# A node-degree histogram split as 64 low and 98 high columns instead of 128 and 49

## The edit

The sides swap their sizes and their makers. The low part is now 6 bits (64 columns) and is made for every group by VectorE as a one-hot; it is the stationary side. The high part has 98 values (100 columns) and is the moving side; it is made by VectorE (V), by GpSimd and ScalarE (G) or by ScalarE (S). Of the 98 groups 54 are V, 32 G and 12 S, where before 59 were V, 28 G and 11 S. GpSimd's ring has 4 buffers instead of 3. The steps now run over the moving columns, so VectorE turns them into differences of neighbouring columns with two operations at the end, and two products with halves of an identity lay the 64 x 98 counts out as 128 x 49. ScalarE's coverage sums, which stood after the last group, are made in the middle of its groups.

```diff
-HI_COLS = 50
-HI_RING = 6
-G_RING = 3
+LO_COLS = 64
+HI_COLS = 100
+LO_RING = 6
+G_RING = 4
 FIRST_TURNS = 'VVVSVVVSVVS' * 2
-LATER_TURNS = 'VGVGVVGVSVGVGVGV'
+LATER_TURNS = 'VGVG' + 'VGVGVGVSVGVG' * 6
...
@@ GpSimd, for each G group
                         nc.gpsimd.tensor_tensor(
-                            lo_hotp[:, i % G_RING, :, :].rearrange("p t (c two) -> p t c two", two=2),
-                            iota_half[:, :].rearrange("p (c two) -> p c two", two=2).unsqueeze(1)
-                            .to_broadcast([P, HT, P // 2, 2]),
-                            lo2[:, g * HT:(g + 1) * HT, :].unsqueeze(2).to_broadcast([P, HT, P // 2, 2]), ALU.subtract
-                        ).then_inc(s_lowp, 1)
+                            hi_hotp[:, i % G_RING, :, :].rearrange("p t (c two) -> p t c two", two=2),
+                            iota_half[:, 0:HI_COLS].rearrange("p (c two) -> p c two", two=2).unsqueeze(1)
+                            .to_broadcast([P, HT, HI_COLS // 2, 2]),
+                            hi2[:, g * HT:(g + 1) * HT, :].unsqueeze(2).to_broadcast([P, HT, HI_COLS // 2, 2]),
+                            ALU.subtract).then_inc(s_lowp, 1)
...
@@ VectorE, for each group
                         last = nc.vector.tensor_tensor(
-                            hi_hot1[:, g % HI_RING, :, :].rearrange("p t (c two) -> p t c two", two=2),
-                            iota_bps[:, 0:HI_COLS].rearrange("p (c two) -> p c two", two=2).unsqueeze(1)
-                            .to_broadcast([P, HT, HI_COLS // 2, 2]),
-                            hi2[:, at, :].unsqueeze(2).to_broadcast([P, HT, HI_COLS // 2, 2]), ALU.is_equal)
+                            lo_hot1[:, g % LO_RING, :, :].rearrange("p t (c two) -> p t c two", two=2),
+                            iota_bps[:, 0:LO_COLS].rearrange("p (c two) -> p c two", two=2).unsqueeze(1)
+                            .to_broadcast([P, HT, LO_COLS // 2, 2]),
+                            lo2[:, at, :].unsqueeze(2).to_broadcast([P, HT, LO_COLS // 2, 2]), ALU.is_equal)
                         if g in plain:
...
                             last = nc.vector.tensor_tensor(
-                                lo_hot1[:, i % 2, :, :].rearrange("p t (c two) -> p t c two", two=2),
-                                iota_bps[:, :].rearrange("p (c two) -> p c two", two=2).unsqueeze(1)
-                                .to_broadcast([P, HT, P // 2, 2]),
-                                lo2[:, at, :].unsqueeze(2).to_broadcast([P, HT, P // 2, 2]), ALU.is_equal)
+                                hi_hot1[:, i % 2, :, :].rearrange("p t (c two) -> p t c two", two=2),
+                                iota_bps[:, 0:HI_COLS].rearrange("p (c two) -> p c two", two=2).unsqueeze(1)
+                                .to_broadcast([P, HT, HI_COLS // 2, 2]),
+                                hi2[:, at, :].unsqueeze(2).to_broadcast([P, HT, HI_COLS // 2, 2]), ALU.is_equal)
...
@@ VectorE, after the last group
+                    dve.wait_ge(s_steps, 1)
+                    dve.wait_ge(s_stepsum, 1)
+                    link(nc.vector.tensor_tensor(step_sums[:, :], step_ps[0:LO_COLS, 1:2 * BLOCKS + 1], step_sums[:, :],
+                                                 ALU.subtract))
+                    nc.vector.scalar_tensor_tensor(out=counted[:, :], in0=step_sums[:, :], scalar=0.5,
+                                                   in1=hist_ps[0:LO_COLS, 0:2 * BLOCKS], op0=ALU.mult, op1=ALU.add
+                                                   ).then_inc(s_counted, 1)
                     dve.wait_ge(s_histall, 1)
-                    nc.vector.tensor_scalar(deg[:, :], hist_ps[:, 0:BLOCKS], 1.0, None, ALU.max).then_inc(s_deg, 1)
+                    nc.vector.tensor_scalar(deg[:, :], below_ps[:, 0:BLOCKS], 1.0, None, ALU.max).then_inc(s_deg, 1)
...
@@ ScalarE
                             for t in range(HT):
-                                last = nc.scalar.activation(lo_step[:, k % 2, t, :], iota_b[:, :], ACT.Sign,
-                                                            bias=half_lo[:, g * HT + t:g * HT + t + 1])
+                                last = nc.scalar.activation(hi_step[:, k % 2, t, :], iota_b[:, 0:HI_COLS], ACT.Sign,
+                                                            bias=half_hi[:, g * HT + t:g * HT + t + 1])
...
                     for i in range(len(stepped)):
+                        if i == len(stepped) // 2:
+                            coverage()
...
-                    act.wait_ge(s_tables, 1)
-                    act.wait_ge(s_limits, 1)
-                    nc.scalar.activation(offset[:, :], rel[:, 0:GROUPS * TILES, 0], ACT.Square, bias=limits[:, 0:1]
-                                         ).then_inc(s_square, 1)
-                    nc.scalar.activation(side[:, :], dst_f[:, 0:GROUPS * TILES], ACT.Sign, scale=-1.0,
-                                         bias=limits[:, 2:3], accum_out=met[:, 0:1]).then_inc(s_met, 1)
-                    act.wait_ge(s_square, 1)
-                    act.wait_ge(s_met, 1)
-                    nc.scalar.activation(side[:, :], offset[:, :], ACT.Sign, scale=-1.0, bias=limits[:, 1:2],
-                                         accum_out=met[:, 1:2]).then_inc(s_met, 1)
                     act.wait_ge(s_steps, 1)
-                    nc.scalar.copy(step_sums[:, :], step_ps[:, 0:BLOCKS]).then_inc(s_stepsum, 1)
+                    nc.scalar.copy(step_sums[:, :], step_ps[0:LO_COLS, 0:2 * BLOCKS]).then_inc(s_stepsum, 1)
...
@@ TensorE
                         for t in range(HT):
-                            last = nc.tensor.matmul(into[:, 0:HI_COLS], low[:, t, :], hi_hot1[:, g % HI_RING, t, :],
+                            last = nc.tensor.matmul(into[0:LO_COLS, 0:HI_COLS], lo_hot1[:, g % LO_RING, t, :], high[:, t, :],
                                                     start=False, stop=False)
...
-                    pe.wait_ge(s_stepsum, 1)
-                    pe.wait_ge(s_differ, 3)
-                    nc.tensor.matmul(hist_ps[:, 0:BLOCKS], differ[:, :], step_sums[:, :],
-                                     start=False, stop=True).then_inc(s_histall, 1)
+                    pe.wait_ge(s_counted, 1)
+                    pe.wait_ge(s_differ, 2)
+                    for k in range(2):
+                        last = nc.tensor.matmul(below_ps[:, 0:BLOCKS], halves[:, k, :], counted[:, k:2 * BLOCKS:2],
+                                                start=(k == 0), stop=(k == 1))
+                    last.then_inc(s_histall, 1)
```

More of the change, by code:

```diff
@@ L134, in build @@
         s_hist = sem("s_hist"); s_histall = sem("s_histall"); s_deg = sem("s_deg"); s_sqrt = sem("s_sqrt")
-        s_iotab = sem("s_iotab"); s_iotap = sem("s_iotap"); s_lowp = sem("s_lowp")
+        s_iotab = sem("s_iotab"); s_iotap = sem("s_iotap"); s_lowp = sem("s_lowp"); s_counted = sem("s_counted")
         s_rs = sem("s_rs")
@@ L154, in build @@
         src_i = sbt("src_i", [P, TT], I32)
-        half_lo = sbt("half_lo", [P, TT], F32)
+        half_hi = sbt("half_hi", [P, TT], F32)
         lo2 = sbt("lo2", [P, TT, 2], BF16)
@@ L204, in build @@
             zeros_b = sbh("zeros_b", [P, P], BF16)
-            differ = sbh("differ", [P, P], F32)
+            halves = sbh("halves", [LO_COLS, 2, P], F32)
             ident_b = sbh("ident_b", [P, P], F32)
[L207 to L211, removed]
+            step_sums = sbh("step_sums", [LO_COLS, 2 * BLOCKS], F32)
+            counted = sbh("counted", [LO_COLS, 2 * BLOCKS], F32)
+            hi_hot1 = sbh("hi_hot1", [P, 2, HT, HI_COLS], BF16)
+            hi_hotp = sbh("hi_hotp", [P, G_RING, HT, HI_COLS], BF16)
+            hi_step = sbh("hi_step", [P, 2, HT, HI_COLS], BF16)
+            lo_hot1 = sbh("lo_hot1", [P, LO_RING, HT, LO_COLS], BF16)
             hist.close()
@@ L278, in _ @@
                     nc.gpsimd.memset(ident_b[:, :], 0.0)
-                    nc.gpsimd.memset(differ[:, :], 0.0)
+                    nc.gpsimd.memset(halves[:, :, :], 0.0)
                     nc.gpsimd.drain().then_inc(s_pad, 1)
@@ L300, in _ @@
                     last.then_inc(s_limits, 1)
[L301 to L304, removed]
+                    for k in range(2):
+                        nc.gpsimd.affine_select(out=halves[:, k, :], in_=halves[:, k, :], compare_op=ALU.not_equal,
+                                                fill=1.0, base=k * LO_COLS, pattern=[[-1, P]], channel_multiplier=1
+                                                ).then_inc(s_differ, 1)
                     pool.wait_ge(s_iotab, 1)
@@ L346, in _ @@
                     for t0, t1 in PAIR_PARTS:
-                        nc.vector.tensor_single_scalar(bits[:, 0, t0:t1], src_i[:, t0:t1], P - 1, ALU.bitwise_and)
-                        nc.vector.tensor_single_scalar(bits[:, 1, t0:t1], src_i[:, t0:t1], 7,
+                        nc.vector.tensor_single_scalar(bits[:, 0, t0:t1], src_i[:, t0:t1], LO_COLS - 1, ALU.bitwise_and)
```

(60 more changed lines are left out.)

## The computation

```python
def _L0_gnn_ref(feat, W1, W2, b, src, dst):
    n = feat.shape[0]
    ones = jnp.ones(src.shape[0], dtype=feat.dtype)
    out_deg = jnp.maximum(jax.ops.segment_sum(ones, src, num_segments=n), 1.0)
    in_cnt = jax.ops.segment_sum(ones, dst, num_segments=n)
    t1 = feat @ W1
    msg = t1[src] + feat[src] * feat[dst] @ W2
    scale = jnp.sqrt(out_deg[src]) * jnp.sqrt(out_deg[dst])
    msg = msg / scale[:, None]
    agg = jax.ops.segment_sum(msg, dst, num_segments=n)
    embed = jnp.where(in_cnt[:, None] > 0, t1 + agg, jnp.zeros_like(t1))
    embed = embed + b
    embed = jax.nn.leaky_relu(embed, negative_slope=0.01)
    norm = jnp.linalg.norm(embed, axis=1, keepdims=True)
    return embed / jnp.maximum(norm, 1e-12)
# result: _layernorm(x + _L0_gnn_ref(x, W1, W2, b, src, dst))
```

## Baseline

| | |
|---|---|
| time, median of 3 runs | 953.57 us (953.03 to 954.36) |
| the profiled execution | 953.38 us, span 951.5 us |
| busy over the span | PE 784.1, PEld 646.8, VectorE 740.8, ScalarE 507.1, GpSimd 630.3 us |
| the chain that ended last | PE 62%, GpSimd 11%, VectorE 10%, issue 7%, ScalarE 5%, DMA 3% |
| `lo_hotp` by GpSimd on that chain | 5% |
| granted TensorE clock, mean | 0.919 |

### Profiler output for the unedited kernel

The page is one execution under the profiler, slowest core; times in us unless marked ns, Lnnn a source line. Parts: engine busy times, 40 slices in busy tenths (PEclk is TensorE's granted clock), DMA queues, the critical chain, the costliest instruction groups (busy, mean ns, idle before and its releaser), DMA issues.

```text
span 951.5 us, 24443 instructions
## 1 busy us (share of the span) xinstructions
PE 784.1 (82%) x9359; PEld 646.8 (68%) x9359; DVE 740.8 (78%) x1648; ACT 507.1 (53%) x1384; POOL 630.3 (66%) x604
## 2 busy tenths in 40 slices
PE   2557454005899999999999999999999999999992
PEld 2447454003688778787788888888888888887871
DVE  9998886897486878778687787878787877787743
ACT  4958877984354545444444454445544455444430
POOL 3789995004777766767777777777767777777600
PEclk9999655555899999999999999999999999999996
DMA  9500000355555555656565665565556656565510
GB/s 311 163 10 2 3 1 1 112 202 179 159 169 170 170 164 153 179 161 181 169 181 170 180 174 166 171 177 173 167 169 177 172 161 185 167 180 162 156 29 17
DMA packets 62445, 137.76 MB, mean 145 GB/s; under 512 B 10646, under 2 KB 36308, under 8 KB 62324
## 3 DMA queue, kind: packets, MB, share of 16 engines
q0 software_dynamic: 34480, 105.55, 39.3%
q1 hardware_dynamic: 27844, 30.60, 9.6%
HBM read 120.07 MB, written 16.03 MB: 143 GB/s over the span
## 4 chain that ended last, share of the span: by engine, by line
PE 62%; POOL 11%; DVE 10%; issue 7%; ACT 5%; DMA 3%; POOLq 1%; DVEq 0%; SPq 0%; ACTq 0%
PE g_ps L931 34%; PE emb_ps L975 9%; PE win_ps L918 9%; PE grp_ps L901 7%; POOL lo_hotp L311 5%; POOL y_rows L783 4%; POOL words L286 2%; PE uvT_ps L953 2%; ACT lo_hotp L485 2%; DVE rest L449 1%; DMA y_rows<-y_parts,idx_tab 1%; DVE stage L455 1%; DMA xb<-in_x_dram 1%; ACT lo_step L491 1%; DVE yp L436 1%
## 5 line engine op out<-in xcount | busy, mean ns | idle before, releaser
L783 POOL DMA_INDIRECT y_rows<-y_parts,idx_tab x520 | 498.6, 959 | 178.9 <-issue 138.0
L931 PE MATMUL g_ps<-yp,counts 128*128 128x512 f32 x1617 | 441.1, 409 | 0.0
L816 ACT CAST counts<-win_ps 128x392 fp32r<-128x392 f32 x528 | 230.5, 489 | 295.3 <-PE win_ps L918 292.9
L931 PEld LDWEIGHTS g_ps<-yp,counts 128*128 128x128 f32 x1617 | 287.0, 190 | 48.3
L1041 DVE TENSOR_TENSOR key_hot<-iota_w,pairs 128x784 bf16<-128x784 bf16 x264 | 148.2, 562 | 135.7 <-PE win_ps L918 134.0
L918 PE MATMUL win_ps<-key_hot,lo_hot 128*128 128x98 bf16 x2112 | 142.8, 211 | 60.4 <-DVE lo_hot L1041 58.0
L1041 DVE TENSOR_TENSOR lo_hot<-iota_w,pairs 128x1024 bf16<-128x1024 bf16 x264 | 179.8, 681 | 0.0
L918 PEld LDWEIGHTS win_ps<-key_hot,lo_hot 128*128 128x128 bf16 x2112 | 110.8, 99 | 99.5 <-DVE lo_hot L1041 66.7
L311 POOL TENSOR_TENSOR lo_hotp<-iota_half,lo 128x2048 bf16<-128x2048 bf16 x28 | 102.1, 3691 | 3.5 <-PE step_ps L583 3.4
L975 PE MATMUL emb_ps<-w_sb,uvT 128*128 128x256 f32 x392 | 97.7, 393 | 2.9 <-ACT uvT L843 2.9
L901 PEld LDWEIGHTS grp_ps<-hot,y_rows 128*128 128x128 bf16 x3120 | 86.1, 96 | 17.6 <-issue 8.6
(11 more groups left out here) (150 smaller groups left out, 753.2 us busy)
## 6 DMA issues: line engine op xcount, KB each, us to landing
y_rows<-y_parts,idx_tab POOLq DMA_INDIRECT x520
y_parts<-stage SPq DMA_DIRECT2D x7, 1152.0 KB, 4.6
xs<-in_x_dram SPq DMA_DIRECT2D x1, 6144.0 KB
xb<-in_x_dram SPq DMA_DIRECT2D x48, 128.0 KB
out_dram<-emb SPq DMA_DIRECT2D x48, 128.0 KB
y_parts<-stage SPq DMA_DIRECT2D x1, 960.0 KB, 5.1
src_i<-in_src_t_dram SPq DMA_DIRECT2D x1, 784.0 KB, 4.6
w_sb<-in_L_gnn_W_dram SPq DMA_DIRECT2D x2, 256.0 KB
```

Of the source, the lines that this page charges most:

```text
L783: nc.gpsimd.indirect_dma_start(out=y_rows[:, k % RING, t, :], out_offset=None, in_=y_dram[:, :], in_offset=bass.IndirectOffsetOnAxis(ap=id ...
L816: nc.scalar.copy(counts[:, c % 2, :, i * WN:(i + 1) * WN], win_ps[:, i % 2, 0:KEYS].rearrange("p (d s) -> p s d", s=BLOCKS)).then_inc(s_cn ...
L931: last = nc.tensor.matmul(g_ps[:, c % 2, :], counts[:, c % 2, s, :], yp[:, s, :], start=(s == 0), stop=(s == BLOCKS - 1))
```

## A guess before measuring

GpSimd, making one group after the other, was taken to set the histogram's pace; 11.5 us saved, minus 2.5 for mutual stops, plus 1 at the end, gave 10 us less: 944 us, range 938 to 951.

## Measured

The edit hardly moved the run time (-0.49%).

The changed kernel takes 948.70 us (median of 5 runs, 948.62 to 950.73) against 953.57 us: a ratio of 0.9951, 95% interval 0.9937 to 0.9966. That is 4.9 us less, where 9.6 us less was forecast. The profiled execution took 949.39 us, its span is 947.5 us.

The account below looks back on a forecast made before the run.

Parts of the forecast that it names:

- GpSimd needs 11.5 us less: Histogram groups, about 55 to 162 us: 32 groups of 1600 elements take 92 us instead of 104, 11 to 12 us fewer.
- 2.5 us of it are lost because engines stop each other: Later histogram groups: per twelve, GpSimd needs 14.4 us and VectorE 14.1, so they sometimes stop each other, costing 2 to 3 us.
- 1 us is gained at the end of the histogram: Histogram end: coverage sums leave, about 2 us, and two VectorE operations and a second small product enter, about 1 us.
- the price of 3.698 us: GpSimd's time for a 2048-element group before the change, scaled to an estimated 2.89 us for 1600 elements.
- VectorE's prices: VectorE in the histogram groups: 0.68 us for 1024 elements and 0.98 us for 1600, from a line through 800 and 2048.
- the half clock: TensorE in the histogram: half clock throughout makes 76 groups take 106 us, time about 955 us; no separate chance given.
- forecast 0.76: TensorE in the histogram: sixteen products of 100 columns take about 0.76 us at full clock, near 1.4 us at half clock.
- 2 us to moving the coverage sums away from the end: Histogram end: three coverage-sum operations, the first taking 0.62 us, leave it, saving about 2 us.
- 1 us for new operations: Histogram end: two VectorE operations and a second small product enter it, costing about 1 us.

## Review

### Why the prediction was right in direction and wrong in size

The prediction said 944 us, by this sum: GpSimd needs 11.5 us less, 2.5 us of it are lost because engines stop each other, and 1 us is gained at the end of the histogram. Measured were 948.70 us, half of the gain. The step that failed is the 2.5 us for engines that stop each other: GpSimd's waits grew by 9.4 us.

**GpSimd's work, right in size, in part by luck.** 32 groups of 2.86 us took 90.5 us where 28 of 3.69 us had taken 102.1: 11.6 us less. The luck: in the kernel before, GpSimd's third group took 2.2 us longer beside VectorE's key operation (5.79 instead of 3.61 us), and the price of 3.698 us that the forecast scaled contained this. The writing itself fell by 9.4 us only; the other 2.2 us are a stop that after the change fell to VectorE. VectorE's prices, 678 and 982 ns, were the forecast 0.68 and 0.98 us. What the histogram gained also came through to the end: the first reciprocal of the degrees came 4.25 us earlier (160.25 against 164.50 us), and the execution was 4.0 us shorter in the profiled runs.

**The waits, 9.4 us instead of 2.5.** This is the main cause of the measured outcome: GpSimd's idle time between its groups rose from 3.4 to 12.8 us. GpSimd began 1.2 us earlier, worked 11.6 us less and waited 9.4 us more, so its last group ended 3.3 us earlier (152.4 against 155.7 us) and not 9. The prediction took the waits for a loss of balance spread over the stretch. They lie in two places, and neither was priced: the restart (9.1 us instead of 3.4) and three waits behind it (3.8 us instead of none).

First, the restart behind the list keys. VectorE's last key operation, with two inputs in SBUF, came up at 55.07 us, while GpSimd made its third of four groups without a break, and got nowhere until the fourth had ended (60.36 us): it took 7.57 us and ended at 62.64 us, 2.3 us behind it; in the kernel before it took 4.59 us and ended 3.0 us sooner. So TensorE freed GpSimd's first buffer only at 69.3 us, 2.9 us later than before, and GpSimd, which had filled its buffers 2.8 us sooner, idled 9.1 us. With one wait more, that stops GpSimd after two groups until the key operation is done, the operation took 2.43 us and the kernel 943.12 us, 5.6 us less. The Trainium skill, page "SBUF — State Buffer", section "SBUF: two separate sides", says that GpSimd and a VectorE operation with two SBUF inputs exclude each other on a shared pair of ports for a whole instruction, and that the loser "fully blocks". The traces agree: 2.43 us without GpSimd beside it, 7.57 us with, and in the kernel before it was GpSimd's third group that lost 2.2 us.

Second, TensorE in the stretch of the list tables. The prediction looked at TensorE by one rival alone, the half clock, gave it 955 us, and had no term for the list tables; it read TensorE from 120 to 140 us (10.68 us busy), where no tables are made. In the kernel before it was busy 14.40 us of the 20 from 80 to 100 us, where there are tables (us, busy PE, PEld, DVE, ACT, POOL, clock, DMA share, GB/s):

```profile
80.00:100.00 20.00, 14.40 (x308) 13.67 (x307) 18.08 (x26) 17.61 (x30) 20.00 (x7) 0.91 0.01 2
```

The clock did as hoped: 0.89 of full from 120 to 140 us, where it had been 0.50. But at the full clock too, sixteen products of 100 columns (0.72 to 0.84 us, forecast 0.76) and the list tables between them made TensorE the limit from 64.2 to 98.8 us, and GpSimd waited 3.8 us more behind it. Where a list table came every four groups instead of every two, these waits fell to 0.6 us and the time to 944.73 us, 4.0 us less. With only 50 of the 100 columns it was 945.62 us, 3.1 us less: the wider product is what makes it too much. In the kernel before there was no such wait.

With both repairs, the added wait and the spread tables, the kernel took 940.94 us, 7.8 us less than the changed kernel; GpSimd's waits were then 5.0 us. That is the forecast gain and 3 us beyond it, so the two places together account for what was missing.

**The end of the histogram, the right sum for a wrong reason.** The prediction credited 2 us to moving the coverage sums away from the end, less 1 us for new operations. From GpSimd's last group to the first reciprocal it was indeed 0.9 us less (7.8 against 8.8 us). But with the sums put back to the end the kernel took 949.42 us, and the reciprocal stood at 160.1 us instead of 160.3: the sums cost nothing there, because TensorE's last five groups, the first two slow (1.51 and 1.33 us instead of 0.72 to 0.84; granted clock 0.66 from 152 to 157 us), end 2.5 us after ScalarE's last sign. What got shorter is the step before: from GpSimd's last group to ScalarE's last sign 3.1 us instead of 4.9, because ScalarE's own last group now ends as GpSimd's last one does (152.5 us) and not 3 us behind it (158.8 against 155.7 us).

**Left open.** Why the key operation got in between GpSimd's second and third group in the kernel before, but not between the third and fourth of the changed one, no trace shows. The group in the fourth buffer is what it waited for: with GpSimd's ring put back from four buffers to three it took 4.75 us. Yet so the kernel took 953.47 us, 4.8 us more, since GpSimd then had a group more to make after the restart and waited 15.2 us in all; its last group ended 2.8 us later, and what the medians differ by beyond that is in no trace.

### What to carry to other kernels

A saving on the engine that sets the pace is worth what is left of it after the waits that other engines end; so list that engine's waits, and ask of each what ends it, before you subtract busy times. Ask also what a faster or deeper-buffered engine does to a neighbour it shares something with: here four buffers without a pause held back the one operation that everything else waited for, and one wait, of 2.9 us that GpSimd would otherwise have idled away later, gave back 5.6 us. When work is moved onto an engine with idle time, price it in the fullest stretch of that engine, not in the mean.

### What the runs showed of the hardware that was not expected

The key operation alone takes 2.43 us, and what it takes beyond that is waiting for GpSimd: 4.59 us in the kernel before, 4.75 us with three buffers, 7.57 us in the changed kernel, each time ending 2.3 us after a group of GpSimd's ended. VectorE's operations with one SBUF input, of the same 128x2176, took 2.42 and 2.41 us beside a busy GpSimd. Its one-hots of 128x1024, of whose two inputs one lies in PSUM, took 673 to 682 ns from 60 to 160 us, whether GpSimd was idle (60.4 to 69.4 us) or busy.

The clock row and the durations can disagree. In the kernel before, the row gives TensorE 1.00 from 20 to 85 us. Yet sixteen products of 50 columns took 0.82 to 0.85 us up to 62 us, as they did where the row says 0.50 (0.84 us at 143.56 us), and 0.57 us from 66.2 us on. Row and products at the restart (the row as above; the products by start and length in us):

```profile
60.00:65.00 5.00, 3.65 (x30) 3.65 (x31) 5.00 (x8) 0.00 (x0) 3.15 (x1) 1.00 0.01 3
...
61.35 0.85 PE L583 MATMUL hist_ps<-hi_hot,lo_hot 128*128 128x50 bf16 x16 [10.97 <-DVE lo_hot L378]
...
66.21 0.57 PE L583 MATMUL hist_ps<-hi_hot,lo_hot 128*128 128x50 bf16 x16
```

So by the durations the kernel before began slowly behind its pause of 11.0 us, as the changed kernel did behind 13.4 us and the one with the added wait behind 8.5 us (both 1.54 us for sixteen products of 100 columns, granted 0.50, the 1.2 GHz level). From the first product to the end of GpSimd's first group TensorE needed 5.0 us before the change (61.35 to 66.39 us) and 5.1 after it (64.20 to 69.27 us): the restart was no dearer, it only came later. Check a granted clock by the length of a known product before you reason from it.
